# State space block: GpSimd multiplies by C in pairs, ScalarE writes the skip term, sums run five units behind

## The chip, the cores and the metric

The kernel runs on one core of a Trainium2 chip. The metric is the device time of one execution in microseconds (us). The kernel before takes 3241.03 us (median of three runs, 3235.91 to 3242.24). All engines are named as the profile names them: PE is TensorE, PEld its weight loads, DVE is VectorE, ACT is ScalarE, POOL is GpSimd, SP is SyncE.

## The reference, cut to what matters

The program computes two transformer-like layers. The change touches the first part of the first layer only, a selective state space model on 8 sequences of 512 tokens with 512 channels:

```
h     = layernorm(x) * (1 + ca) + sa
dbc   = h @ W_in.T                      # 64 + 16 + 16 columns: delta_lr, B, C
delta = softplus(delta_lr @ W_dt.T + b_dt)
a_n   = exp(delta * A[:, n])            # 16 states n
s_n   = scan:  s_n[t] = a_n[t] * s_n[t-1] + delta[t] * B[t, n] * h[t]
y     = sum_n s_n * C[:, n] + h * D     # h * D is the skip term
x     = x + ga * y
```

What follows in the first layer (an expert-choice mixture) and the second layer (attention, a gated network, a mixture of experts) is the same in both kernels.

## The kernel before, in words

`state_space` treats the 8 sequences (batches) one after the other. Channels lie on the partitions, in KT = 4 tiles of 128; tokens lie along the free axis, 512 of them. The work of a batch is 64 units: unit i is state n = i // 4 and channel tile j = i % 4. Each unit passes through all engines, with semaphores between them:

- ACT, `decay_of` (L430): exp(delta * A) for the unit, 128x512. For states with n % 3 != 0, `scale_u` (L424) also multiplies the turned u by B, one 128x512 piece per unit, one state ahead.
- PE, `drive` (L643, L645): brings delta * h * B into PSUM with the channels on the partitions, by products with a diagonal matrix of B (states n % 3 == 0, L643) or by turning the scaled pieces (L645). It works two units ahead, into a ring of three PSUM banks.
- DVE, `scan` (L516): the recurrence, 128x512, into a ring of 8 slots of `state`.
- POOL, `weigh` (L345): multiplies a unit's states by C, spread over the partitions, into a ring of 8 slots of `out_n` (called `state_out` in the profile).
- PE, `sum_out` (L654): turns the result back and adds it up in the four banks `y_ps`, three units behind its own step; the first eight sums of a batch wait until step 8, as the banks are read out until then, and are caught up in pairs.

DVE may not overwrite a slot that POOL has not read, and POOL may not overwrite a slot that PE has not summed. Each engine runs its instructions in the order in which the code issues them. PE at its step i does drive(i + 2), then a piece of `front` for the next batch, then the sums.

The front of the next batch is spread over the 64 steps of this one. It goes through one PSUM bank, `misc`, which ACT must have read before PE writes it again. PE turns normalized x (`turn_x`, L589) at steps 1, 3, 5, 7; ACT writes `hT` and `gated_h` from each piece (`turned_x`, L387 and L389) after its units 6, 8, 10, 12. PE multiplies by W_in at steps 9 to 12 (`project_dbc`, L596), turns B at step 16, and forms delta at steps 18, 20, 22, 24 (L615 to L617); ACT's softplus follows each delta piece at its units 23 to 30 (L401 to L408), and DVE adds its two halves (`add_soft`, L508). POOL multiplies delta by `gated_h` (`u_of`, L327) after its units 30, 32, 34, 36. For the batch after that, DVE takes the statistics of x at units 36 to 40, POOL forms 1/sqrt (`rstd_of`, L319 and L322) after unit 42, and DVE normalizes (`norm_of`, L489) at units 46, 48, 50, 52 and copies the batch's modulation columns (`mod_of`, L494) at 54.

The skip term is made by DVE (`skip_of`, L521): `gated_h` times D, a 128x512 piece at each of the units 10, 11, 18, 19, and PE adds it (`sum_skip`, L661) at steps 13, 14, 21, 22. `add_y` (L529) adds the finished `y_ps` to x at DVE's unit 4 of the next batch.

Of the kernel before, what the change touches and what calls it, by code (L numbers as in the profile page):

```python
# [14 lines left out]
P = 128  # L15
# [7 lines left out]
MODS = 6  # L23
# [156 lines left out]
def state_space(nc, d):  # L180
# [11 lines left out]
    hT = m.sb("hT", [P, KT, SEQ])  # L192
    gated_h = m.sb("gated_h", [P, 2, KT, SEQ])
    delta = m.sb("delta", [P, 2, KT, SEQ])
# [12 lines left out]
    out_n = m.sb("state_out", [P, RING, SEQ])  # L207
    skip_out = m.sb("skip_out", [P, 2, SEQ])
    w_in = m.sb("w_in", [P, KT, NDBC])
# [17 lines left out]
        "scaled_done", "c_stored", "c_in0", "c_in1", "c_in2", "c_in3", "diag_done", "decay_done", "drive_full", "scan_done", "out_done",  # L227
        "skip_done", "skip_summed", "summed", "x_added")}
    block = m.ctx.enter_context(nc.Block())
# [5 lines left out]
    CONSTS = 6  # L235
    NCONST = 4
    SCALED = [n for n in range(NSTATE) if n % 3]
    DIAGONAL = [n for n in range(NSTATE) if n % 3 == 0]
# [72 lines left out]
    def _(pool):  # L311
# [12 lines left out]
        def u_of(f, par, j):  # L324
            pool.wait_ge(s["delta_done"], f * KT + j + 1)
            at_least(pool, s["misc_full"], f * PIECES)
            nc.gpsimd.tensor_tensor(u[:, j], delta[:, par, j], gated_h[:, par, j], ALU.mult).then_inc(s["u_done"], 1)  # L327

# [9 lines left out]

        def weigh(b, i):
            n = i // KT  # L340
            if i % KT == 0:
                pool.wait_ge(s[f"c_in{n % 4}"], (b * 4 + n // 4 + 1) * 16)
            pool.wait_ge(s["scan_done"], b * UN + i + 1)
            at_least(pool, s["summed"], b * UN + i - RING + 1)
            nc.gpsimd.tensor_tensor(out_n[:, i % RING], state[:, i % RING], c_row[:, n % 4], ALU.mult).then_inc(s["out_done"], 1)  # L345

        def step(b, par, last):
            more = last is None or last < BATCH - 1
            if last == 0:
                pool.wait_ge(s["half_set"], 1)  # L350
                pool.wait_ge(s["const_in"], 16 * CONSTS)
                rstd_of(0)
                diag_of(0, 0, 0)
                diag_of(0, 0, 1)
                for j in range(KT):
                    u_of(0, 0, j)
                rstd_of(1)
            for i in range(UN):
                n = i // KT
                if i % KT == 0:  # L360
                    if n + 2 < NSTATE:
                        diag_of(b, par, n + 2)
                    elif more:
                        diag_of(b + 1, 1 - par, n + 2 - NSTATE)
                weigh(b, i)
                if more and i in (30, 32, 34, 36):
                    u_of(b + 1, 1 - par, (i - 30) // 2)
                if i == 42 and (last is None or last < BATCH - 2):
                    rstd_of(b + 2)
# [4 lines left out]
    def _(act):  # L374
# [6 lines left out]
        def turned_x(f, par, j):  # L381
            if j == 0:
                act.wait_ge(s["mod_copied"], f + 1)
                at_least(act, s["skip_done"], (f - 1) * KT)
                at_least(act, s["u_done"], (f - 1) * KT)
            act.wait_ge(s["misc_full"], f * PIECES + XT + j + 1)
            nc.scalar.activation(hT[:, j], misc[:], ACT.Identity, scale=mod[:, 1, j:j + 1],  # L387
                                 bias=mod[:, 0, j:j + 1]).then_inc(s["hT_done"], 1)
            nc.scalar.activation(gated_h[:, par, j], misc[:], ACT.Identity, scale=mod[:, MODS + 1, j:j + 1],  # L389
                                 bias=mod[:, MODS, j:j + 1]).then_inc(s["gated_done"], 1)  # L390

        def split_dbc(f):
# [72 lines left out]
    def _(dve):  # L465
# [26 lines left out]
        def mod_of(b):  # L492
            at_least(dve, s["gated_done"], b * KT)
            nc.vector.tensor_copy(mod[:], d["mod_cols"][:, bass.ds(b, 1)].rearrange("p a v k -> p (a v) k")).then_inc(  # L494
                s["mod_copied"], 1)

        def low_dbc(f):
# [12 lines left out]
        def scan(b, i):  # L510
            slot = i % RING
            if i % 2 == 0:
# [4 lines left out]
                                         ALU.add).then_inc(s["scan_done"], 1)  # L517

        def skip_of(b, par, j):
            at_least(dve, s["skip_summed"], b * KT + j - 1)  # L520
            nc.vector.tensor_scalar(skip_out[:, j % 2], gated_h[:, par, j], skip[:, j:j + 1], None,  # L521
                                    ALU.mult).then_inc(s["skip_done"], 1)

# [7 lines left out]
        def step(b, par, last):  # L531
# [19 lines left out]
            for i in range(UN):  # L551
                scan(b, i)
                if i == 4 and last != 0:
                    add_y(b - 1)
                if i in (10, 11, 18, 19):
                    skip_of(b, par, (10, 11, 18, 19).index(i))
                if more:
# [20 lines left out]
    def _(pe):  # L578
# [3 lines left out]
        def turn_x(f, j):  # L582
            if j == 0:
                pe.wait_ge(s["norm_done"], (f + 1) * TT)
                at_least(pe, s["uT_done"], f * TT)
            else:
                pe.wait_ge(s["gated_done"], f * KT + j)
            for t in range(TT):
                last = nc.tensor.transpose(misc[:, t * P:(t + 1) * P], xn[:, t, j * P:(j + 1) * P], ident[:])  # L589
            last.then_inc(s["misc_full"], 1)  # L590

        def project_dbc(f, k):
            if k == 0:
                pe.wait_ge(s["hT_done"], (f + 1) * KT)
                pe.wait_ge(s["gated_done"], (f + 1) * KT)
            last = nc.tensor.matmul(misc[0:NDBC], w_in[:, k], hT[:, k], start=(k == 0), stop=(k == KT - 1))  # L596
            if k == KT - 1:
                last.then_inc(s["misc_full"], 1)
# [58 lines left out]

        def sum_skip(b, j):
            pe.wait_ge(s["skip_done"], b * KT + j + 1)
            for t in range(TT):  # L660
                last = nc.tensor.matmul(y_ps[t][:, j * P:(j + 1) * P], skip_out[:, j % 2, t * P:(t + 1) * P], ident[:],  # L661
                                        start=False, stop=False, is_transpose=True, skip_group_check=True)
            last.then_inc(s["skip_summed"], 1)
# [14 lines left out]
        def step(b, par, last):  # L678
# [6 lines left out]
            for i in range(UN):  # L685
# [4 lines left out]
                if more:  # L690
                    front(b + 1, i)
                if i < 3 and last != 0:
                    sum_out(b - 1, UN - 3 + i)
                if 8 <= i < 12:
                    sum_out(b, 2 * (i - 8))
                    sum_out(b, 2 * (i - 8) + 1)
                if i >= 12:
                    if i == 12:
                        sum_out(b, 8)
                    sum_out(b, i - 3)  # L700
                if i in (13, 14, 21, 22):
                    sum_skip(b, (13, 14, 21, 22).index(i))

        over_pairs(pe, BATCH, step)
        for i in range(UN - 3, UN):
            sum_out(BATCH - 1, i)
# [2168 lines left out]
```

## Time and profile before

| what | value |
|---|---|
| median of three runs | 3241.03 us |
| the profiled execution's own time | 3241.25 us |
| its span | 3239.1 us, mean granted TensorE clock 0.921 |
| PE busy over the span | 2682.3 us (83%) |
| DVE busy | 2046.0 us (63%) |
| ACT busy | 1648.9 us (51%) |
| POOL busy | 1575.8 us (49%) |
| state space block | from 86.8 us (its first instruction 87.2) to 960.6 us |

The span runs from the first to the last instruction. Shares over the whole span mix six blocks; only the state space block, 27% of the span, holds lines that the change touches. One batch there lasts about 100 us, and the eight batches repeat one pattern. Busy time counts an engine while an instruction is in it, also while that instruction waits for a memory port. A number in square brackets at the end of a timeline row is the idle time of the engine before it, and what ended that idle time.

### The profile page before, as it was taken

Reading aid. Unit: us, or ns where it says so; the run is one execution under the profiler, and the core shown is the slowest. Engines: PE = TensorE matmul, PEld = TensorE weight load, DVE = VectorE, ACT = ScalarE, POOL = GpSimd, SP = SyncE. Lnnn points to the kernel's source line nnn. Section 1 sums busy time; section 2 is a strip of 40 time slices with the busy share of each in tenths; the row PEclk is TensorE's granted clock in tenths of the full one; section 3 lists DMA queues with packets and bytes.
Section 4 is the critical chain, followed back from the end, with each engine's and each line's share of the span. In section 5 each row is a group of like instructions: output and inputs, shape, how many; then the busy total and the mean of one; then the engine's idle time right before and its main releaser. Section 6 shows DMA issues by size and latency. Waiting matters only on the chain. (4 is left out here: it accounts for less than half of the span.)

```text
span 3239.1 us, 58705 instructions
## 1 busy us (share of the span) xinstructions
PE 2682.3 (83%) x18432; PEld 2181.6 (67%) x18433; DVE 2046.0 (63%) x3347; ACT 1648.9 (51%) x4241; POOL 1575.8 (49%) x1459
## 2 busy tenths in 40 slices
PE   5388888888877925898888898699999998399877
PEld 1277777777765614777767776488888887278655
DVE  2389898898875465888878886344444444234445
ACT  0488777887853303888878888311111111133321
POOL 0289999999985623555545554211112122440143
PEclk9599999999998957999999999899999998699898
DMA  3212221122123311111111110321122221664465
GB/s 158 62 50 82 83 81 59 64 83 73 57 74 120 118 50 66 47 60 41 60 48 47 49 52 15 127 68 47 69 72 75 75 75 59 216 200 163 160 198 195
DMA packets 139010, 282.88 MB, mean 87 GB/s; under 512 B 19490, under 2 KB 21026, under 8 KB 137572
## 3 DMA queue, kind: packets, MB, share of 16 engines
q1 hardware_dynamic: 126484, 238.56, 21.9%
q0 software_dynamic: 12256, 40.90, 3.8%
q8 instruction: 147, 2.41, 0.3%
q14 instruction: 123, 1.01, 0.1%
HBM read 188.77 MB, written 90.64 MB: 86 GB/s over the span
## 5 line engine op out<-in xcount | busy, mean ns | idle before, releaser
L345 POOL TENSOR_TENSOR state_out<-state,c_row 128x512 f32<-128x512 f32 x512 | 656.1, 1314 | 66.6 <-DVE state L516 48.0
L516 DVE TENSOR_TENSOR_SCAN state<-decay,drive_ps 128x512 f32<-128x512 f32 x512 | 599.2, 1203 | 84.3 <-PE drive_ps L643 60.7
L1339 POOL TENSOR_TENSOR a_prob<-a_prob,a_inv 128x512 f32<-128x512 f32 x256 | 291.8, 1140 | 340.6 <-DVE a_inv L1540 339.7
L1417 ACT ACTIVATE a_prob<-a_prob,a_top 128x128 f32<-128x128 f32 x1024 | 397.3, 401 | 6.6 <-DVE a_top L1526 6.6
L430 ACT ACTIVATE decay<-delta,a_neg 128x512 f32<-128x512 f32 x512 | 355.1, 714 | 79.9 <-DVE state L516 79.3
L654 PE MATMUL y_ps<-ssm_ident,state_out 128*128 128x128 f32 x2048 | 318.6, 282 | 50.2 <-POOL state_out L345 39.6
L654 PEld LDWEIGHTS y_ps<-ssm_ident,state_out 128*128 128x128 f32 x2048 | 237.5, 144 | 109.8 <-POOL state_out L345 88.5
L424 ACT ACTIVATE u_times_b<-delta_xT,bT 128x512 f32<-128x512 f32 x320 | 227.9, 712 | 5.8 <-PE drive_ps L645 5.8
L2006 ACT CAST f_a_hi<-f_turned 128x512 fp32r<-128x512 f32 x64 | 34.4, 589 | 378.8 <-PE f_turned L2226 378.8
L645 PE MATMUL drive_ps<-ssm_ident,u_times_b 128*128 128x128 f32 x1280 | 202.1, 284 | 25.3 <-ACT u_times_b L424 13.3
L643 PE MATMUL drive_ps<-diag_b,delta_xT 128*128 128x128 f32 x1536 | 205.6, 278 | 5.9 <-DVE state L516 4.7
L1417 ACT ACTIVATION_READ_ACCUMULATOR a_prob<-a_prob,a_top 128x1 f32 x1024 | 204.3, 200 | 0.0
L1641 PE MATMUL a_work<-a_ident,a_prob 128*128 128x128 f32 x1024 | 139.6, 280 | 76.9 <-DVE a_g_lo L1501 52.1
L643 PEld LDWEIGHTS drive_ps<-diag_b,delta_xT 128*128 128x128 f32 x1536 | 188.2, 193 | 9.2 <-DVE state L516 7.7
L1534 DVE TENSOR_TENSOR a_prob<-a_mask,a_score 128x512 f32<-128x512 f32 x256 | 167.4, 674 | 37.1 <-PE a_score L1678 31.1
L1641 PEld LDWEIGHTS a_work<-a_ident,a_prob 128*128 128x128 f32 x1024 | 114.1, 143 | 99.4 <-issue 53.0
L645 PEld LDWEIGHTS drive_ps<-ssm_ident,u_times_b 128*128 128x128 f32 x1280 | 155.0, 147 | 35.1 <-DVE state L516 15.5
L1425 ACT COPY a_probT<-a_work 128x512 f32<-128x512 f32 x256 | 133.7, 589 | 80.8 <-PE a_work L1641 80.7
L777 PE MATMUL a_work<-w_qkv_hi,a_g_lo 128*128 128x512 f32 x384 | 161.5, 421 | 13.5 <-PEq L1628 8.9
L2526 POOL DMA_INDIRECT m_x<-scratch_sorted_y,m_slots x32 | 40.6, 1267 | 262.2 <-DMA scratch_sorted_y<-m_y 184.3
L1526 DVE TENSOR_REDUCE a_top<-a_prob 128x4 f32<-128x512 f32 x256 | 167.3, 674 | 0.0
L778 PE MATMUL a_work<-w_qkv_lo,a_g_hi 128*128 128x512 f32 x384 | 155.2, 404 | 1.3 <-issue 1.3
(341 smaller groups left out, 6733.4 us busy)
## 6 DMA issues: line engine op xcount, KB each, us to landing
c_row<-scratch_c_rows SPq DMA_DIRECT2D x128, 256.0 KB, 3.2
m_x<-scratch_sorted_h SPq DMA_DIRECT2D x72, 256.0 KB, 2.6
scratch_sorted_y<-m_y SPq DMA_DIRECT2D x72, 256.0 KB, 2.1
wmod_sb<-in_L_wmod SPq DMA_DIRECT2D x2, 6144.0 KB, 24.7
x_in<-in_x_rows SPq DMA_DIRECT2D x8, 1024.0 KB, 5.9
x_res<-in_x_rows SPq DMA_DIRECT2D x8, 1024.0 KB, 6.5
scratch_x<-x_res SPq DMA_DIRECT2D x8, 1024.0 KB, 5.5
b_x<-scratch_x SPq DMA_DIRECT2D x8, 1024.0 KB, 7.4
```

The lines of the kernel that those rows point to most:

```text
L345: nc.gpsimd.tensor_tensor(out_n[:, i % RING], state[:, i % RING], c_row[:, n % 4], ALU.mult).then_inc(s["out_done"], 1)
L424: nc.scalar.mul(u_times_b[:, k % 2, tt], uT[:, par, tt], bT[:, par, tt, n:n + 1]).then_inc(s["scaled_done"], 1)
L430: nc.scalar.activation(decay[:, i % RING], delta[:, par, j], ACT.Exp, scale=a_neg[:, j, n:n + 1]).then_inc(s["decay_done"], 1)
L516: nc.vector.tensor_tensor_scan(state[:, slot], decay[:, slot], drive_ps[bank_of(i)][:], 0.0, ALU.mult, ALU.add).then_inc(s["scan_done"], 1)
L643: last = nc.tensor.matmul(out, uT[:, par, t, cols], diag[:, DIAGONAL.index(n) % 3, t], start=True, stop=True)
L645: last = nc.tensor.transpose(out, u_times_b[:, SCALED.index(n) % 2, t, cols], ident[:])
L654: last = nc.tensor.matmul(y_ps[t][:, j * P:(j + 1) * P], out_n[:, i % RING, t * P:(t + 1) * P], ident[:], start=(i == 0), stop=(i >= UN - ...
L1339: nc.gpsimd.tensor_tensor(prob[:, i], prob[:, i], inv[:, i].rearrange("p (a k) -> p a k", k=1).broadcast_to([P, 4, P]), ALU.mult).then_inc ...
L1417: last = nc.scalar.activation(prob[:, i, k], prob[:, i, k], ACT.Exp, scale=-1.0, bias=top[:, i, k:k + 1], accum_out=sums[:, i, k:k + 1])
L1526: nc.vector.tensor_reduce(top[:, i], prob[:, i], AX.X, ALU.min).then_inc(s["top_done"], 1)
L1534: nc.vector.tensor_tensor(prob[:, place(t, n)], mask[:].rearrange("p (a k) -> p a k", a=1).broadcast_to([P, 4, P]), score_ps[n % 4][:], AL ...
L1641: last = nc.tensor.transpose(out[:, j], src[:, j * P:(j + 1) * P], ident[:])
```

## The change

- POOL: `weigh` becomes `weigh_two`. It multiplies units i and i + 1 (same state) in one instruction of 128x1024, with the row of C read twice. It waits for both scans, and for the sums that free both slots.
- The skip term: DVE's `skip_of` is gone. ACT's `turned_x` writes a third form of each turned piece, `skip_out` = piece * (D * scale) + (D * bias). DVE forms these columns, `skip_mod`, 128x8, behind `mod_of` once per batch, and waits for the copy of the columns first.
- `turn_x` and `project_dbc` on PE wait until the third form is written (`skip_made`), where they waited for `gated_done`. `gated_h` has one buffer instead of two, `skip_out` two of four pieces.
- PE: sums run 5 units behind instead of 3; the catching up of a batch's first sums starts at step 10 instead of 8, and lasts over 5 steps. The skip sums are at steps 17, 19, 21, 23.
- `add_y` is at DVE's unit 7 instead of 4; `u_of` and `rstd_of` are one unit later on POOL (31, 33, 35, 37; 43).

```diff
-        def weigh(b, i):
+        def weigh_two(b, i):
             n = i // KT
             if i % KT == 0:
                 pool.wait_ge(s[f"c_in{n % 4}"], (b * 4 + n // 4 + 1) * 16)
-            pool.wait_ge(s["scan_done"], b * UN + i + 1)
-            at_least(pool, s["summed"], b * UN + i - RING + 1)
-            nc.gpsimd.tensor_tensor(out_n[:, i % RING], state[:, i % RING], c_row[:, n % 4], ALU.mult).then_inc(s["out_done"], 1)
+            pool.wait_ge(s["scan_done"], b * UN + i + 2)
+            at_least(pool, s["summed"], b * UN + i - RING + 2)
+            two = slice(i % RING, i % RING + 2)
+            nc.gpsimd.tensor_tensor(out_n[:, two], state[:, two], c_row[:, n % 4:n % 4 + 1].broadcast_to([P, 2, SEQ]),
+                                    ALU.mult).then_inc(s["out_done"], 2)
...
-                weigh(b, i)
-                if more and i in (30, 32, 34, 36):
-                    u_of(b + 1, 1 - par, (i - 30) // 2)
-                if i == 42 and (last is None or last < BATCH - 2):
+                if i % 2:
+                    weigh_two(b, i - 1)
+                if more and i in (31, 33, 35, 37):
+                    u_of(b + 1, 1 - par, (i - 31) // 2)
+                if i == 43 and (last is None or last < BATCH - 2):
                     rstd_of(b + 2)
...
-                at_least(act, s["skip_done"], (f - 1) * KT)
-                at_least(act, s["u_done"], (f - 1) * KT)
+                at_least(act, s["skip_summed"], (f - 1) * KT)
+                at_least(act, s["u_done"], f * KT)
+                act.wait_ge(s["skip_cols"], f + 1)
...
+            nc.scalar.activation(skip_out[:, par, j], misc[:], ACT.Identity, scale=skip_mod[:, 1, j:j + 1],
+                                 bias=skip_mod[:, 0, j:j + 1]).then_inc(s["skip_made"], 1)
...
+            dve.wait_ge(s["mod_copied"], b + 1)
+            at_least(dve, s["skip_made"], b * KT)
+            nc.vector.tensor_tensor(skip_mod[:], mod[:, MODS:MODS + 2], skip[:].rearrange("p (a k) -> p a k", a=1)
+                                    .broadcast_to([P, 2, KT]), ALU.mult).then_inc(s["skip_cols"], 1)
...
-        def skip_of(b, par, j):
-            at_least(dve, s["skip_summed"], b * KT + j - 1)
-            nc.vector.tensor_scalar(skip_out[:, j % 2], gated_h[:, par, j], skip[:, j:j + 1], None,
-                                    ALU.mult).then_inc(s["skip_done"], 1)
...
-                if i == 4 and last != 0:
+                if i == 7 and last != 0:
                     add_y(b - 1)
-                if i in (10, 11, 18, 19):
-                    skip_of(b, par, (10, 11, 18, 19).index(i))
...
-                pe.wait_ge(s["gated_done"], f * KT + j)
+                pe.wait_ge(s["skip_made"], f * KT + j)
...
-                pe.wait_ge(s["gated_done"], (f + 1) * KT)
+                pe.wait_ge(s["skip_made"], (f + 1) * KT)
...
-                if i < 3 and last != 0:
-                    sum_out(b - 1, UN - 3 + i)
-                if 8 <= i < 12:
-                    sum_out(b, 2 * (i - 8))
-                    sum_out(b, 2 * (i - 8) + 1)
-                if i >= 12:
-                    if i == 12:
-                        sum_out(b, 8)
-                    sum_out(b, i - 3)
-                if i in (13, 14, 21, 22):
-                    sum_skip(b, (13, 14, 21, 22).index(i))
+                if i < BEHIND and last != 0:
+                    sum_out(b - 1, UN - BEHIND + i)
+                if FIRST_SUM <= i < FIRST_SUM + BEHIND:
+                    sum_out(b, 2 * (i - FIRST_SUM))
+                    sum_out(b, 2 * (i - FIRST_SUM) + 1)
+                if i >= FIRST_SUM + BEHIND:
+                    sum_out(b, i - BEHIND)
+                if i in (17, 19, 21, 23):
+                    sum_skip(b, par, (i - 17) // 2)
```

BEHIND is 5 and FIRST_SUM is 10.

## Rows read from the trace of the kernel before

**Rows 1.** Busy time by stretch: two parts of one batch (steps 0 to 24, the rest).
```profile
460.33:504.20 43.87, 39.68 (x302) 33.68 (x301) 38.61 (x36) 35.69 (x59) 38.88 (x32) 1.00 0.36 117
504.20:561.60 57.40, 48.76 (x382) 42.97 (x380) 51.42 (x54) 47.09 (x77) 55.73 (x45) 0.97 0.14 41
```

**Rows 2.** Groups of instructions of the state space block: busy us, mean ns, idle before.
```profile
L345 POOL TENSOR_TENSOR state_out<-state,c_row 128x512 f32<-128x512 f32 x512 | 656.1, 1314 | 66.6 <-DVE state L516 48.0 <-PE y_ps L654 15.9
L521 DVE TENSOR_SCALAR skip_out<-gated_h,skip_d 128x512 f32<-128x512 f32 x32 | 42.7, 1333 | 0.0
L389 ACT ACTIVATE gated_h<-misc_ps,mod_now 128x512 f32<-128x512 f32 x32 | 24.8, 775 | 0.0
```

**Rows 3.** Timeline of DVE over one batch: start us, us, instruction, [idle before].
```profile
446.09 0.25 DVE L494 COPY mod_now<-mod_cols 128x32 f32 x1
446.25 5.90 DVE L516 TENSOR_TENSOR_SCAN state<-decay,drive_ps 128x512 f32<-128x512 f32 x5
...
474.26 3.68 DVE L521 TENSOR_SCALAR skip_out<-gated_h,skip_d 128x512 f32<-128x512 f32 x1
...
535.73 1.40 DVE L489 TENSOR_SCALAR x_norm<-x_in,ln_mv,ln_rstd 128x512 f32<-128x512 f32 x1 [1.50 <-POOL ln_rstd L322]
...
547.34 0.25 DVE L494 COPY mod_now<-mod_cols 128x32 f32 x1
```

**Rows 4.** Timeline of ACT over the same batch.
```profile
463.20 0.78 ACT L387 ACTIVATE hT<-misc_ps,mod_now 128x512 f32<-128x512 f32 x1 [3.17 <-PE misc_ps L589]
463.87 0.77 ACT L389 ACTIVATE gated_h<-misc_ps,mod_now 128x512 f32<-128x512 f32 x1
...
491.06 0.69 ACT L401 ACTIVATE softplus_tmp<-misc_ps,b_dt 128x512 f32<-128x512 f32 x1 [2.17 <-PE misc_ps L617]
...
510.20 1.93 ACT L430 ACTIVATE decay<-delta,a_neg 128x512 f32<-128x512 f32 x3
```

**Rows 5.** Timeline of PE over the same batch.
```profile
451.54 1.06 PE L643 MATMUL drive_ps<-diag_b,delta_xT 128*128 128x128 f32 x8
...
462.56 0.60 PE L589 MATMUL misc_ps<-ssm_ident,x_norm 128*128 128x128 f32 x4
...
473.68 1.07 PE L596 MATMUL misc_ps<-hT,w_in 128*96 128x512 f32 x2 [0.65 <-ACT gated_h L389]
...
490.62 0.39 PE L617 MATMUL misc_ps<-dbc_hi,w_dt_lo 64*128 64x512 f32 x1
...
498.53 0.60 PE L661 MATMUL y_ps<-ssm_ident,skip_out 128*128 128x128 f32 x4
498.97 1.06 PE L643 MATMUL drive_ps<-diag_b,delta_xT 128*128 128x128 f32 x8
...
510.42 0.65 PE L645 MATMUL drive_ps<-ssm_ident,u_times_b 128*128 128x128 f32 x4 [1.93 <-ACT u_times_b L424]
```

**Rows 6.** Waits from 402.9 to 460.33 us: total us, times, longest.
```profile
PEld y_ps L654 <- POOL state_out L345: 10.3, 17, 1.5
```

**Rows 7.** Timeline of POOL in the last batch: three states' worth of work.
```profile
909.35 1.04 POOL L336 TENSOR_TENSOR diag_b<-ssm_ident,bT 128x512 f32<-128x512 f32 x1
910.36 14.84 POOL L345 TENSOR_TENSOR state_out<-state,c_row 128x512 f32<-128x512 f32 x12
```

**Rows 8.** Groups of POOL instructions, shapes apart: the nearest to 128x1024.
```profile
L2497 POOL TENSOR_TENSOR ex_lo<-moe_stage,ex_hi 128x1024 fp32r<-128x1024 f32 x14 | 33.5, 2390 | 28.3 <-ACT ex_hi L2536 27.2
```

**Rows 9.** Stretches of 4 us: busy PE, PEld, DVE, ACT, POOL, then PE's clock.
```profile
156.00:160.00 4.00, 1.06 (x10) 0.82 (x9) 3.04 (x3) 4.00 (x8) 4.00 (x4) 1.00 0.09 27
160.00:164.00 4.00, 2.96 (x17) 2.56 (x16) 2.33 (x2) 4.00 (x8) 3.72 (x4) 0.53 0.15 40
...
468.00:472.00 4.00, 3.22 (x25) 2.47 (x26) 4.00 (x4) 4.00 (x7) 4.00 (x5) 1.00 0.64 224
...
508.00:512.00 4.00, 2.07 (x18) 1.79 (x17) 4.00 (x4) 3.97 (x7) 3.92 (x4) 0.98 0.22 70
512.00:516.00 4.00, 4.00 (x23) 3.80 (x23) 4.00 (x5) 4.00 (x8) 4.00 (x4) 0.60 0.00 0
```

More of the change, by code:

```diff
@@ L192, in state_space @@
     hT = m.sb("hT", [P, KT, SEQ])
-    gated_h = m.sb("gated_h", [P, 2, KT, SEQ])
+    gated_h = m.sb("gated_h", [P, KT, SEQ])
     delta = m.sb("delta", [P, 2, KT, SEQ])
@@ L207, in state_space @@
     out_n = m.sb("state_out", [P, RING, SEQ])
-    skip_out = m.sb("skip_out", [P, 2, SEQ])
+    skip_out = m.sb("skip_out", [P, 2, KT, SEQ])
+    skip_mod = m.sb("skip_mod", [P, 2, KT])
     w_in = m.sb("w_in", [P, KT, NDBC])
@@ L227, in state_space @@
         "scaled_done", "c_stored", "c_in0", "c_in1", "c_in2", "c_in3", "diag_done", "decay_done", "drive_full", "scan_done", "out_done",
-        "skip_done", "skip_summed", "summed", "x_added")}
+        "skip_cols", "skip_made", "skip_summed", "summed", "x_added")}
     block = m.ctx.enter_context(nc.Block())
@@ L236, in state_space @@
     NCONST = 4
+    BEHIND = 5
+    FIRST_SUM = 2 * BEHIND
     SCALED = [n for n in range(NSTATE) if n % 3]
@@ L326, in u_of @@
             at_least(pool, s["misc_full"], f * PIECES)
-            nc.gpsimd.tensor_tensor(u[:, j], delta[:, par, j], gated_h[:, par, j], ALU.mult).then_inc(s["u_done"], 1)
+            nc.gpsimd.tensor_tensor(u[:, j], delta[:, par, j], gated_h[:, j], ALU.mult).then_inc(s["u_done"], 1)
         def diag_of(b, par, n):
@@ L388, in turned_x @@
                                  bias=mod[:, 0, j:j + 1]).then_inc(s["hT_done"], 1)
-            nc.scalar.activation(gated_h[:, par, j], misc[:], ACT.Identity, scale=mod[:, MODS + 1, j:j + 1],
+            nc.scalar.activation(gated_h[:, j], misc[:], ACT.Identity, scale=mod[:, MODS + 1, j:j + 1],
                                  bias=mod[:, MODS, j:j + 1]).then_inc(s["gated_done"], 1)
+            nc.scalar.activation(skip_out[:, par, j], misc[:], ACT.Identity, scale=skip_mod[:, 1, j:j + 1],
+                                 bias=skip_mod[:, 0, j:j + 1]).then_inc(s["skip_made"], 1)
         def split_dbc(f):
@@ L656, in sum_out, with sum_skip @@
             last.then_inc(s["summed"], 1)
-        def sum_skip(b, j):
-            pe.wait_ge(s["skip_done"], b * KT + j + 1)
+        def sum_skip(b, par, j):
+            pe.wait_ge(s["skip_made"], b * KT + j + 1)
             for t in range(TT):
-                last = nc.tensor.matmul(y_ps[t][:, j * P:(j + 1) * P], skip_out[:, j % 2, t * P:(t + 1) * P], ident[:],
+                last = nc.tensor.matmul(y_ps[t][:, j * P:(j + 1) * P], skip_out[:, par, j, t * P:(t + 1) * P], ident[:],
                                         start=False, stop=False, is_transpose=True, skip_group_check=True)
@@ L691, in step @@
                     front(b + 1, i)
-                if i < 3 and last != 0:
-                    sum_out(b - 1, UN - 3 + i)
-                if 8 <= i < 12:
-                    sum_out(b, 2 * (i - 8))
-                    sum_out(b, 2 * (i - 8) + 1)
-                if i >= 12:
-                    if i == 12:
-                        sum_out(b, 8)
-                    sum_out(b, i - 3)
-                if i in (13, 14, 21, 22):
-                    sum_skip(b, (13, 14, 21, 22).index(i))
+                if i < BEHIND and last != 0:
[7 more added lines that the diff above has]
+                    sum_skip(b, par, (i - 17) // 2)
         over_pairs(pe, BATCH, step)
-        for i in range(UN - 3, UN):
+        for i in range(UN - BEHIND, UN):
             sum_out(BATCH - 1, i)
```

## The prediction

> **What bounds the kernel now.** Only the state space block changes, so I left the page after its table of engines and went to the stretches, then the timelines of ACT, PE and DVE over one batch, and last the groups. Two equal instructions give the period: the copy of the modulation columns starts at 446.09 and at 547.34, 101.25 us apart [rows 3]. Seven of the eight batches carry the next batch's front.
>
> The stretches split a batch in two [rows 1]. From PE's step 0 to step 24 (43.9 us) PE is busy for 39.7, POOL for 38.9, DVE for 38.6. In the rest (57.4 us) POOL is busy for 55.7, and PE for 48.8. So "POOL is the bound" holds for the second part only. The timelines tell what holds the first. There is a chain in which the one `misc` bank goes back and forth:
>
> 1. PE turns the first piece of x at 462.56 [rows 5]; ACT, idle before, starts on it at 463.20 [rows 4] and has no idle time until its last `gated_h`, for which PE waits at 473.68 [rows 5]. That is 10.2 us of pure ACT work.
> 2. PE does the products with W_in beside double sums, and ends the first delta piece at 491.01 (490.62 + 0.39) [rows 5]: 17.3 us.
> 3. ACT starts the softplus at 491.06 and is full until 510.20 [rows 4]: 19.1 us; PE waited 1.93 for ACT's piece until 510.42 [rows 5].
> 4. From there to the next first turn (462.56 + 101.25 = 563.81) 53.4 us: here POOL counts.
>
> With the hand-overs, 0.6 + 10.2 + 0.3 + 17.3 + 0.1 + 19.1 + 0.2 + 53.4 = 101.2.
>
> **The change part by part.**
>
> *Third form on ACT.* `gated_h` starts 0.67 after `hT` (463.87 - 463.20) [rows 4]; a third read of the same bank is the same kind of instruction. Four of them lie in link 1, which is ACT alone, and PE may not go on before the third: 4 x 0.665 = **+2.66** a batch, seven times = +18.6, and once more in the prologue, where turning and reading alternate with nothing beside them: +2.7. What could cover it is slack between 462.56 and 473.68, and ACT has none. Bounds: 0 if `add_y`'s move or DVE's pace hid it, 4 x 0.775 = 3.1 by the mean of one [rows 2].
>
> *Skip sums.* Up to the first delta piece PE did two, now one (17). A skip sum takes 0.44 of PE (498.53 to 498.97) [rows 5]: **-0.44** in link 2. The double sums move from steps 8-11 to 10-14, but as many sums (13) lie between step 9 and step 17 before and after.
>
> *Skip off DVE.* It costs 42.7 us in all, 5.3 a batch [rows 2], one of them 3.68 alone, for an operation on 512 columns [rows 3]. Yet it stands while PE works through link 2, and DVE is ahead of PE then, so I give nothing in the seven; in the last batch, which has no front, between 0 and 3.68, taken 1.5, as POOL had work in hand to cover the rest.
>
> *Pairs on POOL.* The trace has no such operation in this block. The nearest is a product-like operation of 128x1024 at 2390 ns [rows 8]. Single ones run 12 in 14.84, so 1.24 each [rows 7], 2.47 for two. So a pair saves between 0 (if it were only two in one) and 0.17 by issue pace (2 x 1.24, less 2.35 with the same 0.04 overlap, is 0.12) or, mean against mean, 2 x 1.314 - 2.39 = 0.24 [rows 2, 8]. Taken: 0.17, 32 of them 5.4 a batch. By the Trainium skill's page "GPSIMD Engine Reference", section "Elementwise — side-by-side cycle accounting", 2048 columns of such an operation take 4497 ns; half of that, an estimate, is 2.25 for a pair, and the saving would be 0.22 and some 1.6 a batch more. In link 4 the saving reaches the path only in part. DVE's normalization waits for POOL's rstd (1.50) [rows 3]. Until then POOL must do the same units, and now one more, as rstd follows unit 43 instead of 42. Six or seven pairs save 1.1, the added unit costs 1.2: nothing.
>
> *Sums five behind.* PE waited 10.3 us a batch for POOL in this part [rows 6]. What it costs on the path can be read where diagonal states begin: the third of five scans from 446.25 ends near 449.8 [rows 3], and the drive of unit 60, which needed only that, starts at 451.54 [rows 5]. So 1.8, and 0.6 of such a wait behind it: **-2.4**. Against it on DVE: the new small column product with its wait for the copy, 0.25 like the copy itself [rows 3] and as much again for the hand-over at worst, taken 0.3; the wait for rstd 0.2 later; a normalization behind a pair instead of a single, up to 1.05 (of its 1.40 some 0.9 is waiting [rows 3]), taken 0.3. Link 4: **-1.6**. In the batch before the last, without statistics and rstd, POOL alone sets the pace: 32 units x 0.085 = 2.7, and two more units of lag at half price: -4. In the last batch 12 units and a diagonal take 15.8 [rows 7], six pairs save 1.0 of it, 64 units 5.4, and the skip 1.5; the ring opens two units later, +1: -5.9. The end waits for one pair instead of one unit and one more sum, +0.4 beyond what lag covers.
>
> *Clock.* The same late ACT leaves PE waiting longer: between steps 5 and 9 it has about 4 us of work in some 11. After a stretch with PE busy 2.07 of 4 us the granted clock was 0.60 in the next, and after 1.06 of 4 it was 0.53; at 3.22 of 4 in 468 to 472 it stayed at 1.00 [rows 9]. So a fall to 1.2 GHz just before link 2 is likelier than not, and link 2 is dense PE work at 2.4 GHz now. The price by rows: 0.60 over 4 us is 3.2 us at half clock, 1.6 us of work lost; a little more, as the stretch boundaries cut it, 1.75. Between 0 and 2 x 1.75 a batch; taken **+1.75** seven times.
>
> **The sum.** Prologue +2.7; seven times (2.66 - 0.44) = +15.5; link 4 six times -1.6 = -9.6; batch before the last -4; last -5.9; end +0.4: -0.9. With the clock 7 x 1.75 = +12.2: +11.3. The profiled execution took 3241.25 (its span 3239.1), 0.2 above the median of the runs: 3241.25 + 11.3 = 3252.6, given as 3252.
>
> **The rivals.**
>
> *A, the clock holds.* All else as above: 3240. For it: it held at 1.00 through 468 to 472 [rows 9]; against it: PE is far emptier there now.
>
> *B, POOL was the bound throughout* (the faster side). Its load falls by 5.4 a batch, the path from DVE's skip by 3.7 once, and the third form is hidden since ACT is busy for 35.7 of 43.9 us [rows 1]: POOL's 94.6 us a batch [rows 1] set the period, which falls by about 5 in each of eight, -40 + 2.7: 3204. It decides if ACT catches up between its pieces, that is, if PE reaches step 9 at the same time after step 1 as before. Against it: ACT has no idle time from 463.20 on. Half of this effect (about 3220) is as likely as the whole.
>
> *C, pairs hold DVE up.* DVE's operations with both inputs in SBUF, or none in PSUM, stretch beside POOL: the skip took 3.68 where others of its line took far less (mean 1.33) [rows 2, 3]. Eight of them a batch are left (four `add_soft`, four normalizations). If each waits a pair's extra 1.1 they cost 8.8, half of it on the path: 4.4 x 7 = +31 on top of the sum without clock: 3271. It decides if they meet POOL in mid-instruction each time; the three normalizations after the first don't now. The Trainium skill says so ("SBUF — State Buffer", section "Who interferes with whom"): whoever starts first of DVE with two SBUF inputs and GpSimd holds the shared ports for the whole instruction, so a pair holds them twice as long. The 3.68 row agrees with a holding, even over several instructions.
>
> *D, the change doesn't do what it says:* a pair costs twice a single. Then the 5.4 and 2.7 of the last two batches are lost, +8 on any of the others; I hold 1 in 20 for it, within the forecast's 0.42, and the ranges take it in.
>
> **How the numbers follow.** This kernel tells 0.2%, 6.5 us, from no change, so slower is above 3247.5, faster below 3234.5. My forecast (third form on the path, clock falls) 0.42; A 0.20; B and its half 0.28; C 0.10. The forecast's own spread (clock price 0 to 3.5 a batch, pair saving 0 to 0.24) leaves 0.04 of it within 0.2%; of A 0.04 goes to faster and 0.02 to slower. Faster 0.04 + 0.28 = 0.32, less 0.02 for halves of B that end within: 0.30. Same 0.04 + 0.14 + 0.02 = 0.20. Slower 0.38 + 0.02 + 0.10 = 0.50. As cases of both signs are many, the forecast's own range is 3243 to 3265. The whole range reaches to the foot of B and to C: 3207 to 3271.
>
> **What would show it.** Right: `turned_x` takes 2.0 instead of 1.34 a piece with ACT full from the first turn to the third form of the last; PE's first W_in product comes about 13.8 us after the first turn of x (11.1 now) and waits for `skip_out`; the clock column under 1.00 in the 4 us around it; pairs of 2.3 to 2.4 us; PE waiting for `state_out` far less than 10.3 a batch; period about 103.6 (101.25 + 2.66 - 0.44 - 1.6 + 1.75). Wrong: W_in products within 11.5 us of the first turn, or a period below 100; `add_soft` or normalizations above 2 us on the mean would show C. The prediction fails above all if POOL's rstd comes earlier than I have it, as link 4 then shrinks by up to 1.5 more a batch.

## The result, and the profile after

The changed kernel takes 3279.75 us (median of four runs, 3266.37 to 3280.71) against 3238.99 us before: ratio 1.0116, 95% interval 1.0088 to 1.0145. It is slower, as forecast, but by 41 us and not by 11, and it lies outside the range (3207 to 3271). A second set of runs, later, gave 3287.07 us and 1.0162 (1.0141 to 1.0184). The first execution that was profiled is the shortest of its four runs (3266.37). Its state space block ends 45 us later than before (`add_y`'s last piece starts at 1004.9 against 959.9), and in the second trace the next block starts 48 us later than before (1013.8 against 966.0). The first trace's total is only 25 us longer than before. Most of the difference (16.5 of 20 us) lies in the last of the six blocks, which the change doesn't touch.

The profile page's groups of the block's two main lines (busy us, mean ns, idle before), the answer to [rows 2]:

```profile
L529 DVE TENSOR_TENSOR_SCAN state<-decay,drive_ps 128x512 f32<-128x512 f32 x512 | 599.2, 1206 | 136.4 <-PE drive_ps L649 85.3
L349 POOL TENSOR_TENSOR state_out<-state,c_row 128x1024 f32<-128x1024 f32 x256 | 607.0, 2388 | 154.5 <-PE y_ps L660 79.4
```

and, from the groups of the state space block, two small ones of the changed kernel:

```profile
L498 DVE TENSOR_SCALAR x_norm<-x_in,ln_mv,ln_rstd 128x512 f32<-128x512 f32 x32 | 50.6, 1598 | 11.7 <-POOL ln_rstd L325 11.7
L503 DVE COPY mod_now<-mod_cols 128x32 f32<-128x32 f32 (+1 forms) x8 | 9.5, 1192 | 0.0
```

The same two in the kernel before:

```profile
L489 DVE TENSOR_SCALAR x_norm<-x_in,ln_mv,ln_rstd 128x512 f32<-128x512 f32 x32 | 21.7, 694 | 12.2 <-POOL ln_rstd L322 12.2
L494 DVE COPY mod_now<-mod_cols 128x32 f32<-128x32 f32 (+1 forms) x8 | 1.8, 227 | 0.0
```

POOL's work fell by 49 us, 6.1 a batch; the pair takes 2388 ns, and 2390 was the row it was priced from [rows 8]. None of it shortened the block: POOL is idle for 154.5 us before its products instead of 66.6 [rows 2], DVE for 136.4 us before its scans instead of 84.3. The normalizations, of 128x512 each, take 1.6 us on the mean instead of 0.69. In the kernel before the first of a batch took 1.40 and the others about 0.5, as this row of its DVE timeline shows:

```profile
539.30 0.52 DVE L489 TENSOR_SCALAR x_norm<-x_in,ln_mv,ln_rstd 128x512 f32<-128x512 f32 x1
```

The chain of the prediction gives five marks a batch on PE: first turn of x, first W_in product, end of the first delta piece, first turn of u, next first turn of x. A link is the time from one mark to the next. These are the medians over the batches with a front (six or seven), read from PE's timeline of each kernel, in us; "falls" counts batches in which the second link took over 17.8 and the granted clock fell in it.

| kernel | turn to W | W to delta | delta to turn of u | to next turn | falls | total |
|---|---|---|---|---|---|---|
| before | 11.8 | 17.3 | 34.9 | 37.9 | 0 of 7 | 3235 to 3239 |
| changed | 13.8 | 16.9 | 36.5 | 41.8 | 1 of 7 | 3279.8 |
| changed, second trace | 13.8 | 16.9 | 36.5 | 41.8 | 2 of 7 | 3287.1 |

In the kernel before the clock fell too, but in the first link: in five of the seven batches the granted clock was 0.57 to 0.68 in the last 4 us ahead of the first W_in product. Its first link took 11.6 us or more in those, and 11.1 in the two others, of which the prediction worked out one. In the changed kernel the clock was 0.97 or more there in all seven.

DVE's timeline of the changed kernel (start, us, instruction, idle before) and POOL's beside it, the answer to [rows 3]:

```profile
562.58 2.50 DVE L498 TENSOR_SCALAR x_norm<-x_in,ln_mv,ln_rstd 128x512 f32<-128x512 f32 x1 [1.42 <-POOL ln_rstd L325]
565.00 2.32 DVE L529 TENSOR_TENSOR_SCAN state<-decay,drive_ps 128x512 f32<-128x512 f32 x2
567.24 1.75 DVE L498 TENSOR_SCALAR x_norm<-x_in,ln_mv,ln_rstd 128x512 f32<-128x512 f32 x1
568.92 2.32 DVE L529 TENSOR_TENSOR_SCAN state<-decay,drive_ps 128x512 f32<-128x512 f32 x2
571.16 1.74 DVE L498 TENSOR_SCALAR x_norm<-x_in,ln_mv,ln_rstd 128x512 f32<-128x512 f32 x1
...
578.97 1.50 DVE L503 COPY mod_now<-mod_cols 128x32 f32 x1
```

```profile
566.34 2.37 POOL L349 TENSOR_TENSOR state_out<-state,c_row 128x1024 f32<-128x1024 f32 x1 [1.55 <-issue]
570.26 2.36 POOL L349 TENSOR_TENSOR state_out<-state,c_row 128x1024 f32<-128x1024 f32 x1 [1.54 <-DVE state L529]
574.16 2.36 POOL L349 TENSOR_TENSOR state_out<-state,c_row 128x1024 f32<-128x1024 f32 x1 [1.54 <-DVE state L529]
```

Read the two together. A pair starts at 566.34 and ends at 568.71. The normalization is issued at 567.24, in its middle, and ends at 568.99, 0.28 behind the pair: 1.47 of its 1.75 us pass while the pair is under way. Only then come two scans (568.92 to 571.24); the pair of the scan that ended at about 570.1 starts at 570.26; and the next normalization, at 571.16, is again in its middle. The two engines take turns in a fixed phase of 3.9 us for two units, each idle or waiting while the other works, though DVE's own work is 2.8 and POOL's 2.4.

The clock did not do what was forecast. Stretches of 4 us (busy PE, PEld, DVE, ACT, POOL, then the clock), answering [rows 9]:

```profile
492.00:496.00 4.00, 1.65 (x13) 1.41 (x14) 4.00 (x6) 4.00 (x7) 4.00 (x2) 1.00 0.13 43
496.00:500.00 4.00, 1.60 (x13) 1.39 (x14) 3.55 (x4) 4.00 (x7) 0.09 (x1) 1.00 0.98 314
500.00:504.00 4.00, 4.00 (x26) 2.94 (x26) 1.22 (x1) 4.00 (x8) 0.32 (x1) 1.00 0.11 17
```

PE is as empty as was worked out, and the granted clock stays at 1.00 (2.4 GHz).

### The profile page after: what moved, and what is told of

It reads as the page before. It is cut to its first block and busy times, and to the rows that moved or that the text cites. A ratio compares the mean times of both kernels' runs of the same rounds, so it can differ in the third digit from the quotient of the medians.

```text
span 3264.3 us, 58158 instructions
## 1 busy us (share of the span) xinstructions
PE 2664.9 (82%) x18432; PEld 2182.8 (67%) x18433; DVE 2037.6 (62%) x3323; ACT 1667.7 (51%) x4273; POOL 1531.7 (47%) x1203
## 5 line engine op out<-in xcount | busy, mean ns | idle before, releaser
L529 DVE TENSOR_TENSOR_SCAN state<-decay,drive_ps 128x512 f32<-128x512 f32 x512 | 599.2, 1206 | 136.4 <-PE drive_ps L649 85.3
L349 POOL TENSOR_TENSOR state_out<-state,c_row 128x1024 f32<-128x1024 f32 x256 | 607.0, 2388 | 154.5 <-PE y_ps L660 79.4
L660 PEld LDWEIGHTS y_ps<-ssm_ident,state_out 128*128 128x128 f32 x2048 | 248.1, 146 | 33.2 <-issue 21.9
L651 PE MATMUL drive_ps<-ssm_ident,u_times_b 128*128 128x128 f32 x1280 | 204.0, 286 | 55.4 <-DVE state L529 41.7
L649 PE MATMUL drive_ps<-diag_b,delta_xT 128*128 128x128 f32 x1536 | 208.2, 280 | 14.2 <-DVE state L529 12.4
```

The costliest lines, as they stand in the source:

```text
L349: nc.gpsimd.tensor_tensor(out_n[:, two], state[:, two], c_row[:, n % 4:n % 4 + 1].broadcast_to([P, 2, SEQ]), ALU.mult).then_inc(s["out_don ...
L529: nc.vector.tensor_tensor_scan(state[:, slot], decay[:, slot], drive_ps[bank_of(i)][:], 0.0, ALU.mult, ALU.add).then_inc(s["scan_done"], 1)
L649: last = nc.tensor.matmul(out, uT[:, par, t, cols], diag[:, DIAGONAL.index(n) % 3, t], start=True, stop=True)
L651: last = nc.tensor.transpose(out, u_times_b[:, SCALED.index(n) % 2, t, cols], ident[:])
L660: last = nc.tensor.matmul(y_ps[t][:, j * P:(j + 1) * P], out_n[:, i % RING, t * P:(t + 1) * P], ident[:], start=(i == 0), stop=(i >= UN - ...
```

## The experiments

Eleven kernels ran, and the changed one a second time. Each is compared with the kernel before on its own chip. The changed kernel itself gave 3279.75 and 3287.07 us in two such sets, so totals of different sets that lie within some 8 us of each other tell nothing; the links do. "Theory P" is the lockstep of pairs and DVE at a shared port; "theory U" the moves by one unit on POOL; "rival R" the late catching up of the sums.

### One part of the change at a time

**Single multiplications in the changed kernel.**

```diff
-                if i % 2:
-                    weigh_two(b, i - 1)
+                weigh_two(b, i)
```

Here `weigh_two` multiplies one unit, 128x512, as before.

> The changed kernel, but GpSimd multiplies by C in single 128x512 instructions again; third form on ScalarE and sums five behind stay. Theory P (pairs hold the port that VectorE's normalizations and its copy of the modulation columns need): the four normalizations go from 1.6 us on the mean back to about 0.75, the copy from 1.5 to 0.25, the period from 109 to about 103 (101.25 + 2.7 for the third form, less up to 1), the state space block about 40 us shorter than in the changed kernel. Rival R (the later start of the sums leaves GpSimd idle 7.6 us at unit 8 of each batch, and that is the loss): the period stays near 109, as that wait stays.

Measured 3265.27 us, 1.0093 (1.0072 to 1.0114). Links 13.8, 16.9, 36.1, 38.3; period 106.5, clock falls in three batches. The normalizations are back at 0.69 us on the mean, as in the kernel before, and the last link loses 3.5. So P is right about them and about the pairs. It was too hopeful on the size: 14.5 us less instead of about 40. The copy stays at 1.24 us (a single's length), the small product of columns behind it takes 0.92 on the mean (0.17 with pairs), and the third link stays at 36.1 for a reason that is not the pair. R had the period stay near 109, and it fell to 106.5; but that the late sums cost something is not refuted by this run.

**Pairs alone.**

```diff
-                weigh(b, i)
-                if more and i in (30, 32, 34, 36):
+                if i % 2:
+                    weigh(b, i - 1)
+                if more and i in (31, 33, 35, 37):
...
```

Here `weigh` multiplies two units, 128x1024.

> The kernel before with the pairs alone (the multiplications by delta and 1/sqrt one unit later on GpSimd, as in the change); skip on VectorE, sums three behind. Theory P: normalizations 1.6 us and copy 1.5 us as in the changed kernel, and the skip multiplications, which want the same port, no shorter than before; period 101.25 + 6 = 107, if not more, as sums three behind wait for a whole pair; total +1.2% to +1.8%. Rival R: without the later sums no loss, period 100 to 101.

Measured 3269.13 us, 1.0114 (1.0087 to 1.0140): the pairs alone, with POOL's products by delta and 1/sqrt one unit later, lose as much as the whole change. Links 11.8, 17.3, 36.5, 42.4; normalizations 1.60 us, copy 1.5:

```profile
L492 DVE TENSOR_SCALAR x_norm<-x_in,ln_mv,ln_rstd 128x512 f32<-128x512 f32 x32 | 50.6, 1596 | 11.3 <-POOL ln_rstd L322 11.3
```

There are no late sums in this kernel, so R can't be what lost the time here. The skip multiplications, which want the same port, stay at 1.35 us on the mean (1.33 before).

**Third form alone.**

```diff
+            nc.scalar.activation(skip_out[:, par, j], misc[:], ACT.Identity, scale=skip_mod[:, 1, j:j + 1], ...)
...
-                pe.wait_ge(s["gated_done"], f * KT + j)
+                pe.wait_ge(s["skip_made"], f * KT + j)
```

> The kernel before with the skip term alone as ScalarE's third form; single multiplications, sums three behind with their catch-up at step 8. From the chain of the one misc bank: first turn of x to first W_in product 13.2 us instead of 11.1, of it 2.66 more on ScalarE; the rest of the batch as before; period 103.5, total +0.5% (+16 to +20 us). If ScalarE had cover, the period stays at 101.25 and the total is the same or up to 5 us less.

Measured 3254.68 us, 1.0058 (1.0038 to 1.0079): 19 us more, within the 16 to 20 expected. Links 14.1, 17.3, 34.9, 37.9: only the first moves, by more than the expectation's 13.2 us. The second turn of x and the W_in product wait for ACT, on PE's timeline:

```profile
373.55 0.66 PE L592 MATMUL misc_ps<-ssm_ident,x_norm 128*128 128x128 f32 x4 [2.31 <-ACT skip_out L395]
...
380.71 1.07 PE L599 MATMUL misc_ps<-hT,w_in 128*96 128x512 f32 x2 [1.53 <-ACT skip_out L395]
```

**Sums five behind alone.**

```diff
-                    sum_out(b - 1, UN - 3 + i)
+                    sum_out(b - 1, UN - BEHIND + i)
...
```

BEHIND is 5; the catching up starts at step 10, and x is added at unit 7.

> The kernel before with the sums five behind alone (catch-up from step 10, x added at unit 7); singles, skip on VectorE. From the prediction's link 4: TensorE no longer waits for GpSimd in the second part, 1.9 to 2.4 us less a batch: period 99 to 99.5, total 12 to 16 us less (-0.4%). Rival R (the late start of the sums costs): period above 103, total slower by 0.5% or more.

Measured 3225.12 us, 0.9964 (0.9948 to 0.9979), faster by 12 us on the ratio. Links 11.2, 17.3, 34.9, 35.9: 2.05 less in the last link, where the prediction had 2.1 to 2.4 for this part. The late sums by themselves gain, so R falls. Of the three parts two cost and one gains, and the one that gains was hidden in the change.

### The costs of the pairs, taken apart

**DVE's port users at odd units, in the changed kernel.**

```diff
-                    if i in (46, 48, 50, 52):
-                        norm_of(b + 2, (i - 46) // 2)
-                    if i == 54:
+                    if i in (47, 49, 51, 53):
+                        norm_of(b + 2, (i - 47) // 2)
+                    if i == 55:
```

> The changed kernel with only the place of VectorE's port users moved: normalizations behind units 47, 49, 51, 53 instead of 46, 48, 50, 52, the copy of the columns behind 55 instead of 54. So each asks for the port just when a pair becomes ready, not in the middle of one. Theory P (lockstep: two scans, then a normalization that waits out the pair that those scans released): the last three normalizations fall from 1.74 to about 0.5 and the copy from 1.5 to 0.25, link u0turn to next turn from 41.8 to 37 to 38, total 25 to 35 us less than the changed kernel (3245 to 3255). If a pair wins the port again as its scans end at the same moment, each waits a whole pair (2.5) and it gets slower by up to 3 us a batch. Rival (pair length itself, not the port): no difference.

Measured 3258.03 us, 1.0064 (1.0042 to 1.0085), 22 us less than the changed kernel for a move by one unit. The last link falls from 41.8 to 36.5. DVE's timeline:

```profile
445.63 2.12 DVE L498 TENSOR_SCALAR x_norm<-x_in,ln_mv,ln_rstd 128x512 f32<-128x512 f32 x1
447.67 2.32 DVE L529 TENSOR_TENSOR_SCAN state<-decay,drive_ps 128x512 f32<-128x512 f32 x2
449.91 0.51 DVE L498 TENSOR_SCALAR x_norm<-x_in,ln_mv,ln_rstd 128x512 f32<-128x512 f32 x1
450.35 2.31 DVE L529 TENSOR_TENSOR_SCAN state<-decay,drive_ps 128x512 f32<-128x512 f32 x2
452.59 0.52 DVE L498 TENSOR_SCALAR x_norm<-x_in,ln_mv,ln_rstd 128x512 f32<-128x512 f32 x1
...
455.27 1.35 DVE L498 TENSOR_SCALAR x_norm<-x_in,ln_mv,ln_rstd 128x512 f32<-128x512 f32 x1
...
458.79 0.15 DVE L503 COPY mod_now<-mod_cols 128x32 f32 x1
```

The pairs are as long as in the changed kernel and only the places of the five DVE instructions differ. Two of the normalizations are at 0.5 us again and the copy at 0.15; the first still meets a pair and the last POOL's product that builds a diagonal (`diag_b`, 128x512, 1.05 us), and the mean of all is 1.04 us (1.60 in the changed kernel). That shows theory P by the one change that tells it from the pair's length. POOL runs through in this stretch (four pairs in 10.24). In five of seven batches the second link took 18.5 with the clock down, against one in the changed kernel's first trace, which hid some 7 us of the gain. The Trainium skill's page "SBUF — State Buffer", section "Who interferes with whom", says that a copy or scalar operation of DVE in a two-port mode and a GpSimd instruction lock each other out for a whole instruction; the 1.75 and 0.51 us of one and the same instruction, in the middle of a pair and between two pairs, agree.

**POOL's products by delta and its 1/sqrt earlier, in the changed kernel.**

```diff
-                if more and i in (31, 33, 35, 37):
+                if more and i in (29, 31, 33, 35):
-                if i == 43 and ...:
+                if i == 41 and ...:
                     rstd_of(b + 2)
```

> The changed kernel with GpSimd's four multiplications by delta behind units 29, 31, 33, 35 (31 to 37 in the change) and its 1/sqrt behind unit 41 (43). Theory U (what the pairs push back by a unit is on the path: TensorE's first turn of u waits for the fourth product): first delta piece to first turn of u goes from 36.5 to 34.9 or less, and VectorE's wait for 1/sqrt (1.4) goes; 2 to 3 us a batch, total 14 to 20 us less than the changed kernel. If neither is on the path: the same total.

Measured 3277.14 us, 1.0129 (1.0103 to 1.0154): no gain to speak of. The third link does fall, from 36.5 to 34.8. This row of PE's timeline, the first turn of u, is of the changed kernel, without this move, and shows what went away:

```profile
553.19 0.96 PE L632 MATMUL misc_ps<-ssm_ident,softplus_tmp 128*128 128x128 f32 x4 [2.68 <-POOL softplus_tmp L330]
```

That wait is gone. But 1/sqrt, now in time (DVE waits 0.3 for it), only lets the second normalization meet a pair from the front: 2.67 us where it was 1.75. The last link stays at 42.0. And the second link took 18.6 in five of seven batches, 1.7 each, so 7 us more than in the changed kernel's first trace. U is right for one link, and wrong that DVE's wait for 1/sqrt costs time while the lockstep lasts.

**Both moves.**

> The changed kernel with both moves: port users of VectorE at odd units and GpSimd's products by delta and 1/sqrt two units earlier. Links: turn to W 13.8 and W to delta 16.9 (or 18.6 where TensorE's clock falls) as in the changed kernel, delta to first turn of u 34.8 (36.5), to the next turn about 37.5 (41.8). Total 24 to 32 us less than the changed kernel, 3248 to 3256, still slower than before by the third form. If the two don't add: 3258.

Measured 3253.51 us, 1.0056 (1.0035 to 1.0078). Links 13.9, 18.6, 34.8, 38.0. The two moves don't add: from the odd units alone (1.0064, 1.0042 to 1.0085) this can't be told apart. The third link gives 1.7 less, as with the early products alone, and the last takes it back (38.0 against 36.5). With 1/sqrt earlier, the first two normalizations meet pairs (1.78 and 2.68 us in one batch), and the mean is back at 1.31 from 1.04.

**Pairs and five behind, skip on DVE, both moves.**

> Pairs and sums five behind as in the change, skip term on VectorE as before, normalizations and copy at odd units, multiplications by delta and 1/sqrt early: pairs with both of their costs taken away. Theory P + U: GpSimd's 5 us less a batch can show at last, period 97 to 99, total 3195 to 3215. If pairs cost by themselves: above 3225.

Measured 3226.60 us, 0.9963 (0.9951 to 0.9975). Links 11.1, 17.3, 34.8, 37.6. The hope of 3195 to 3215 falls: the pairs are no better than singles with five behind (3225, last link 35.9). The port's cost is not gone here: the normalizations still take 1.31 us on the mean (0.69 with singles), since the first two meet pairs. Whether pairs would gain without it was not tried.

### The ScalarE chain

**Pieces behind ScalarE's units 6, 7, 8, 9, on top of both moves.**

```diff
-                    if i in (6, 8, 10, 12):
-                        turned_x(b + 1, 1 - par, (i - 6) // 2)
+                    if i in (6, 7, 8, 9):
+                        turned_x(b + 1, 1 - par, i - 6)
```

> The kernel of the run before it, with ScalarE's three forms of the four pieces behind its units 6, 7, 8, 9 instead of 6, 8, 10, 12, so that three units of other ScalarE work less lie between the first turn of x and the last form. If the third form costs because it lengthens a ScalarE chain without slack: first turn of x to first W product falls from 13.8 to 11.0 to 11.5, total 15 to 20 us less. If TensorE's turns at steps 1, 3, 5, 7 set the time instead: 13.8 as before and no gain.

Measured 3238.17 us, 1.0007 (0.9994 to 1.0021), 15 us less. The first link falls from 13.9 to 11.9 (11.0 to 11.5 expected). So the third form costs as a link in a chain without slack, and can be covered by taking other ScalarE work out of that chain. With this and the two other moves the whole change is where the kernel before was.

### What is left of the change, alone

**Five behind and 1/sqrt at unit 40.**

> The kernel before with the sums five behind and 1/sqrt two units earlier on GpSimd (behind unit 40 instead of 42). VectorE waited 16.3 us in all for it in the kernel with the sums alone, some 4 of them in the start; so 1 to 2 us less a batch than that kernel, total 3210 to 3220, the best so far. If VectorE's gain is given back at the drives: the same as with the sums alone (3225).

Measured 3222.72 us, 0.9951 (0.9934 to 0.9968). Last link 35.3 (35.9 with the sums alone). DVE's wait for 1/sqrt falls from 16.3 to 3.4 us in all. The last link gains 0.6 a batch where 1 to 2 were expected; what holds DVE instead was not looked into. The totals (0.9951 and 0.9964) can't be told apart.

**The same with the denser pieces.**

> The kernel before with sums five behind, 1/sqrt at unit 40, and ScalarE's two forms behind units 6, 7, 8, 9. First turn of x to first W product from 11.1 to 10.4 or 10.5, where VectorE's scans bind; total 3 to 6 us less than without the denser pieces (3217 to 3220). If ScalarE then is late with the decays: no gain, or up to 3 us more.

Measured 3220.74 us, 0.9960 (0.9944 to 0.9976); from the one before it this can't be told apart. The first link falls to 10.5 as expected, and the second rises to 18.4 in the median. It is over 17.8 in six of seven batches: the granted clock falls in five of them (0.92 to 0.94 over the link), and in the sixth PE waits 2.7 us for a scan. One of the falls:

```profile
359.00:363.00 4.00, 3.18 (x28) 2.71 (x27) 4.00 (x6) 3.73 (x7) 4.00 (x4) 1.00 0.33 119
363.00:367.00 4.00, 2.36 (x10) 1.55 (x9) 4.00 (x5) 4.00 (x7) 4.00 (x5) 0.75 0.52 172
367.00:371.00 4.00, 4.00 (x23) 2.93 (x23) 4.00 (x4) 4.00 (x7) 2.95 (x3) 0.82 0.49 182
```

PE is fuller ahead of this fall than ahead of the clock that held in the changed kernel, where it was busy for 1.6 of 4 us twice in a row. But that doesn't decide it, as the next run shows.

**The changed kernel again.**

> The changed kernel again, for a second trace. Its first trace is of the shortest run (3266), the others took 14 us more. If TensorE's clock falls in the links after the first W product in more batches (each 1.7 us, as in the kernel with the odd units), those links show 18.6 instead of 16.9 in most batches and the state space block is 8 to 12 us longer than in the first trace; if not, the difference lies behind the block.

Measured 3287.07 us. The second link took 18.5 in two batches instead of one, and the next block starts 2.8 us later than in the first trace (1013.8 against 1011.0), not 8 to 12. In the first of the two the fall shows (the clock column), at the W_in product:

```profile
608.00:612.00 4.00, 1.61 (x10) 1.11 (x9) 3.10 (x3) 4.00 (x7) 0.00 (x0) 0.89 1.01 304
612.00:616.00 4.00, 4.00 (x17) 2.65 (x16) 1.12 (x1) 4.00 (x8) 0.00 (x0) 0.69 0.04 11
```

PE was busy for 1.61 of 4 us here, as in the stretch above in which the clock held. In the last 4 us ahead of the first W_in product PE is busy for 1.53 us in each of the fourteen batches of the two traces, and the clock fell in three of them. So PE's busy share ahead of it doesn't tell them apart. In the last link of this batch it is down as well (0.50 from 693 to 699), and the link takes 42.9 instead of 41.7. One fall more in the second link and this one are the 2.8 us, and the rest of the 9 us between the two traces lies behind the block: from the start of the last block to the end it is 449.1 us in the first and 455.4 in the second (465.6 in the trace of the kernel before). What makes that block's time vary is open; it is the same code in all of them. It limits what one execution tells about the change, and the links above don't suffer from it.

## Why the prediction was wrong

It had the sign and most of the mechanism, and missed the size by a factor of three and a half. By its own steps:

- *The chain* [rows 3 to 5] held as the frame: each part of the change moved its own link. One mark of it was not read but taken from the period: the next first turn of x came at 567.20 and not at 563.81. The batch that was worked out is the odd one of its kernel, with a last link of 41.3 us where the others have 37.9.
- *Third form on ACT, +2.66 a batch*: right. 13.80 against 11.12 us in the batch that was worked out, +2.4 on the mean of six; +19 us alone. Taking other work out of ACT's chain gave 2 us a batch back.
- *Skip sums, -0.44*: right (16.9 against 17.3). *Skip off DVE, nothing*: consistent with it; the links with the skip on DVE are no longer for that.
- *Pairs save 5.4 of POOL's time a batch*: right (6.1), and off the path in the batches with a front, as it said.
- *Sums five behind, -2.4*: right; 2.05 less in the last link alone, -12 us in all.
- *A normalization behind a pair, 0.3, and the copy 0.25 as before*: this is the step that failed. The last three normalizations measure 1.74 us instead of 0.5, the first 2.5 instead of 1.4, the copy 1.5 instead of 0.25: 3.7 + 1.1 + 1.25 = 6.1 us of DVE's time a batch. Moved by one unit, they gave 5.3 us a batch back in the last link, some 32 us over six batches. The prediction had the mechanism as rival C, with 1.1 us for each of eight operations. It gave it 0.10, because "the three normalizations after the first don't now". That was read off a phase which belongs to single products: they ended when the normalizations came. A pair is released by every second scan, and a normalization behind every second scan meets its middle each time. C had two things wrong as well. Its four `add_soft` got shorter (0.73 us on the mean, 1.01 before), so not every operation that it named is held up: where in the pattern it stands decides. And its sign, over 2 us on the mean, was set too high: 1.6 was enough.
- *The products by delta and 1/sqrt one unit later*: for 1/sqrt the prediction had nothing, and for the products by delta no term at all. The first turn of u waited 2.68 us for POOL, and the third link is 1.6 longer (1.2 with singles). With the products two units earlier it is 34.8 again.
- *Clock, +1.75 a batch*: the price was near (16.9 to 18.5 in a batch where it falls) and the chance wrong: one and two of seven in the changed kernel. The condition that was read from the rows, PE's busy share, doesn't hold: 1.6 of 4 us without a fall in one execution and with one in another, and 3.18 and 2.36 with one. Which batches it hits, the runs don't tell.

In sum, in the block: up to the first turn of x beside the first batch +1.0 us (forecast +2.7). Then six periods of +7.5, as +2.4, -0.4, +1.7 and +3.8 in the four links, together +45.1 (forecast 2.37 each, +14.2). From the last first turn to the end of the block -1.0 (forecast -5.5). That is +45 against +11. Links three and four, put at -1.6 and measured at +5.5, add 43 us to the forecast; the clock that held takes about 10 off again.

Singles with third form and five behind (3265) are slower than the third form alone (3255), though five behind gains 10 to 12 elsewhere. Between those two traces the third link is 1.2 us a batch longer, in which PE's first turn of u waits 1.87 us for POOL's later product by delta (no such wait in the third form alone), and the last is 0.5 longer where five behind should give 2 less. There the copy of the columns takes 1.24 us instead of 0.25. That this accounts for the last link is argued from the durations, and was not tried by itself.

## What to carry to other kernels

Before an instruction on GpSimd is made longer, list what VectorE does beside it that needs the shared port. Ask at which moment of the long instruction each of them will come, not how often they wait now. A fixed phase between two engines turns an occasional wait into one at every turn, and moving the user by one unit can undo it (41.8 to 36.5 us here). A load that is taken off an engine counts only where that engine ends the wait, while a form added to an engine inside a chain through one buffer counts nearly in full, however idle the engine is over the batch. And when a change has three parts, run each alone: here the one that gains (0.9964) was covered by two that cost.

## What the runs showed of the hardware

- One VectorE instruction of 128x512 (normalization, SBUF to SBUF) took 0.51 us between two GpSimd products and 1.75 us in the middle of one; a copy of 128x32 took 0.15 to 0.25 or 1.24 to 1.5. The products beside them lost less: 10.24 us for four pairs instead of 9.4.
- A GpSimd product of 128x1024 takes 2388 ns where two of 128x512 take 2 x 1314, also with a row that is read twice.
- TensorE's clock stayed at 2.4 GHz through 8 us in which the engine was busy for 40% in one execution of the changed kernel, and fell to 1.2 GHz after a stretch as empty in another. In the changed kernel a fall ahead of the dense products cost 1.6 to 1.7 us; in other kernels of this case the second link took 1.0 to 2.9 us more with the clock down.
